# Projection stage of a fused recurrent-attention layer: the square of queries and keys split over ScalarE and GpSimd, with a new order of work on every engine

## The diff under test

The square of the two query tiles goes to ACT as an activation right behind the last silu; POOL squares the two key tiles alone, and each has its own semaphore. The body of every engine is put in a new order. On DVE the statistics stand behind the last tap, and the first tap of the next supertile stands around the normalization. On PE the first projection of a supertile and the transposition of the small rows move to the end of the body. POOL's load of x comes first in the body, four supertiles ahead in place of five, and SP stores keys and values one step later.

```diff
@@ SP
             def body(X):
-                before2, here = shifted(X, -2), shifted(X, 0)
+                before2, before, here = shifted(X, -2), shifted(X, -1), shifted(X, 0)
+                if before:
+                    store_kv(before)
                 if before2:
                     store_scale(before2)
                 if here:
                     store_xnT(here)
                     store_qk(here)
                     store_diag(here)
-                    store_kv(here)
@@ POOL
-            def square(X):
+            def square_k(X):
                 n, b, u = X
                 since(pool, rows_ready, n)
                 pool.wait_ge(act_ready, n * 3 + 2)
-                pool.tensor_tensor(sq[:, :, :], qkvT[u][:, 0:4, :], qkvT[u][:, 0:4, :], ALU.mult)\
-                    .then_inc(sq_ready, 1)
+                pool.tensor_tensor(sq[:, 2:4, :], qkvT[u][:, 2:4, :], qkvT[u][:, 2:4, :], ALU.mult)\
+                    .then_inc(sq_k_ready, 1)
 
             def body(X):
-                before, here, ahead3, ahead5 = shifted(X, -1), shifted(X, 0), shifted(X, 3), shifted(X, 5)
+                before, here, ahead3, ahead4 = shifted(X, -1), shifted(X, 0), shifted(X, 3), shifted(X, 4)
+                if ahead4:
+                    load_x(ahead4)
+                if here:
+                    square_k(here)
                 if ahead3:
                     rstd_of(ahead3)
-                if here:
-                    square(here)
-                if ahead5:
-                    load_x(ahead5)
                 if before:
                     norms(before)
@@ DVE
                 if here:
-                    convolve(here, 0, 0, 3)
-                if ahead3:
-                    statistics(ahead3)
+                    convolve(here, 1, 0, 3)
+                if ahead:
+                    halo(ahead)
                 if here:
-                    convolve(here, 0, 3, NM)
-                    convolve(here, 1, 0, 3)
+                    convolve(here, 1, 3, NM)
+                    convolve(here, 2, 0, 2)
                 if before:
                     take_small(before)
                 if here:
-                    convolve(here, 1, 3, NM)
-                if ahead:
-                    halo(ahead)
-                if here:
-                    convolve(here, 2, 0, 2)
                     convolve(here, 2, 2, 4)
+                    convolve(here, 2, 4, NM)
+                if ahead3:
+                    statistics(ahead3)
                 if before:
                     scalars(before)
-                if here:
-                    convolve(here, 2, 4, NM)
+                if ahead:
+                    convolve(ahead, 0, 0, 3)
                 if ahead3:
                     normalize(ahead3)
+                if ahead:
+                    convolve(ahead, 0, 3, NM)
@@ ACT
+            def square_q(X):
+                n, b, u = X
+                since(act, rows_ready, n)
+                act.wait_ge(act_ready, n * 3 + 1)
+                act.activation(sq[:, 0:2, :], qkvT[u][:, 0:2, :], ACT.Square).then_inc(sq_q_ready, 1)
...
+                if here:
+                    silu(here, 0)
                 if ahead:
-                    evacuate_proj(ahead, 0)
+                    evacuate_proj(ahead, 1)
+                if here:
+                    silu(here, 1)
                 if before:
                     tanh_of(before)
                 if ahead:
-                    evacuate_proj(ahead, 1)
                     evacuate_proj(ahead, 2)
                 if here:
-                    silu(here, 0)
-                    silu(here, 1)
+                    silu(here, 2)
+                    square_q(here)
                 if ahead:
                     evacuate_proj(ahead, 3)
                 if here:
-                    silu(here, 2)
+                    copy_kv(here, 0)
+                    copy_gram(here)
                 if ahead:
                     evacuate_proj(ahead, 4)
+                    evacuate_proj(ahead, 5)
+                if ahead2:
+                    evacuate_x(ahead2, 0)
                 if here:
-                    copy_gram(here)
-                    copy_kv(here, 0)
                     copy_kv(here, 1)
-                if ahead:
-                    evacuate_proj(ahead, 5)
-                if here:
                     copy_kv(here, 2)
                 if ahead2:
-                    evacuate_x(ahead2, 0)
+                    evacuate_x(ahead2, 1)
+                if here:
+                    copy_kv(here, 3)
                 if before:
                     take_scales(before)
                 if here:
                     take_rows(here)
                 if ahead2:
-                    evacuate_x(ahead2, 1)
-                if here:
-                    copy_kv(here, 3)
+                    evacuate_proj(ahead2, 0)
@@ PE
-                if before:
-                    turn_small(before)
                 if ahead:
-                    project(ahead, 0)
                     project(ahead, 1)
                     project(ahead, 2)
                     project(ahead, 3)
-                    project(ahead, 4)
-                if before:
-                    turn_scales(before)
                 if here:
                     gram_blocks(here)
                 if ahead:
-                    project(ahead, 5)
+                    project(ahead, 4)
+                if here:
+                    turn_kv(here, 0)
                 if ahead2:
                     turn_x(ahead2, 0)
+                if ahead:
+                    project(ahead, 5)
                 if here:
-                    turn_kv(here, 0)
+                    rows(here)
                     turn_kv(here, 1)
                     turn_kv(here, 2)
-                    rows(here)
+                if before:
+                    turn_scales(before)
+                if ahead2:
+                    turn_x(ahead2, 1)
+                if here:
                     turn_kv(here, 3)
                 if ahead2:
-                    turn_x(ahead2, 1)
+                    project(ahead2, 0)
+                if here:
+                    turn_small(here)
```

More of the change, by code:

```diff
@@ L148, in phase_project @@
         act_ready = sem("act_ready")
-        sq_ready = sem("sq_ready")
+        sq_q_ready = sem("sq_q_ready")
+        sq_k_ready = sem("sq_k_ready")
         kv_turned = sem("kv_turned")
@@ L501, in silu @@
                     since(act, gram_ready, n - 1)
-                    since(act, sq_ready, n - 1)
+                    since(act, sq_k_ready, n - 1)
                     since(act, stored_qkT[u], 16 * b)
@@ L626, in rows @@
                 pe.wait_ge(gram_free, n + 1)
-                pe.wait_ge(sq_ready, n + 1)
+                pe.wait_ge(sq_q_ready, n + 1)
+                pe.wait_ge(sq_k_ready, n + 1)
                 pe.sem_inc(waits_passed, 1)
```

## The program it belongs to

```python
xn = _layernorm(x, axis=-1)
q_in = silu(causal_dwconv(xn @ Wq, wq_conv))   # 4 taps for each channel
k_in = silu(causal_dwconv(xn @ Wk, wk_conv))
v_in = silu(causal_dwconv(xn @ Wv, wv_conv))
beta = sigmoid(xn @ Wb)
# later, in the delta rule:
q = q * rsqrt(sum(q * q, -1) + 1e-06)           # for each head
k = k * rsqrt(sum(k * k, -1) + 1e-06)
kb @ swapaxes(k)                                # in blocks of 32 tokens
```

## Where the time went without the edit

| | |
|---|---|
| time, median of 3 | 2767.89 us (2763.1 to 2774.56) |
| the profiled execution: its time / its span | 2778.78 us / 2777.1 us |
| busy share of the span: PE, DVE, ACT, POOL | 87%, 79%, 54%, 67% |
| granted TensorE clock, mean | 0.939 of full speed |
| the 18 taps (L399), 576 instructions | 434.8 us, 817 ns each |
| the square (L321), 32 instructions | 126.8 us, 3961 ns each |
| projections (L593), 768 matmuls | 350.5 us, 607 ns each, idle before them 1.4 us |

### Its profile

One profiled execution on the slowest core, in us unless ns is written; L12 is line 12 of the kernel. 1 busy time (PEld: TensorE's weight loads), 2 busy tenths in 40 slices (PEclk: granted clock), 3 DMA queues, 4 the chain that ended last, 5 costly groups with the idle time before them and its releaser, 6 DMA issues.

```text
span 2777.1 us, 73564 instructions
## 1 busy us (share of the span) xinstructions
PE 2426.0 (87%) x22820; PEld 1805.7 (65%) x22820; DVE 2197.3 (79%) x5766; ACT 1503.1 (54%) x3973; POOL 1863.4 (67%) x1494
## 2 busy tenths in 40 slices
PE   4989999995187755899999999999999999999996
PEld 2544544443177755677777777777777777777774
DVE  5899999995975997367777778777787777777774
ACT  3767777774044323345565555655556555565552
POOL 2565666655888870267777777777777777777775
PEclk9999999997589977589999999999999999999996
DMA  9555555555999976334444444444444444444431
GB/s 333 176 172 171 174 172 177 181 168 168 278 254 285 257 199 185 78 72 102 95 103 108 99 99 95 102 108 101 98 94 102 108 104 96 93 102 108 106 87 38
DMA packets 643090, 391.99 MB, mean 141 GB/s; under 512 B 425209, under 2 KB 591810, under 8 KB 636866
## 3 DMA queue, kind: packets, MB, share of 16 engines
q1 hardware_dynamic: 613458, 332.03, 45.5%
q10 hardware_dynamic: 22704, 34.75, 3.7%
q0 software_dynamic: 6848, 24.24, 3.0%
HBM read 239.14 MB, written 151.78 MB: 141 GB/s over the span
## 4 chain that ended last, share of the span: by engine, by line
PE 50%; DVE 4%; issue 3%; ACT 2%; POOL 1%; SPq 0%; DVEq 0%; DMA 0%; POOLq 0%; ACTq 0%
PE rec_bank L1954 6%; PE rec_bank L1895 5%; PE rec_bank L1987 5%; PE rec_bank L1997 4%; PE rec_bank L2030 4%; PE rec_bank L1936 3%; PE rec_bank L1966 3%; PE rec_bank L2032 3%; PE rec_bank L2079 2%; PE rec_bank L2021 2%; PE rec_bank L1941 2%; PE rec_bank L1976 2%; ACT resid L1761 2%; PE rec_bank L1925 1%; PE rec_bank L1912 1%
## 5 line engine op out<-in xcount | busy, mean ns | idle before, releaser
L399 DVE SCALAR_TENSOR_TENSOR acc<-pre,taps,acc 128x512 f32<-128x512 f32 x576 | 434.8, 817 | 5.4 <-ACT acc L494 5.2
L906 PE MATMUL mix_bank<-chan,toep 128*128 128x128 f32 x1024 | 223.7, 303 | 158.2 <-ACT short L857 65.2
L593 PE MATMUL bank<-xnT,w_qkv 128*128 128x512 f32 x768 | 350.5, 607 | 1.4 <-ACT xnT L484 1.4
L1375 POOL TENSOR_TENSOR roots<-ssq,half_exp 128x24 f32<-128x24 f32 x64 | 278.0, 4343 | 20.7 <-DVE ssq L1496 20.7
L906 PEld LDWEIGHTS mix_bank<-chan,toep 128*128 128x128 f32 x1024 | 169.0, 207 | 165.8 <-issue 118.4
L1761 ACT ACTIVATE resid<-rec_bank 64x256 f32<-64x256 f32 x256 | 97.0, 379 | 328.4 <-PE rec_bank L1954 323.1
L321 POOL TENSOR_TENSOR sq<-qkvT 128x2048 f32<-128x2048 f32 x32 | 126.8, 3961 | 204.4 <-ACT qkvT L505 204.4
L593 PEld LDWEIGHTS bank<-xnT,w_qkv 128*128 128x128 f32 x768 | 142.4, 192 | 160.1 <-issue 110.5
L1355 POOL TENSOR_TENSOR mixed<-short,w_short 128x512 f32<-128x512 f32 x64 | 66.8, 1044 | 241.3 <-DVE w_short L1617 241.3
L846 ACT ACTIVATE chan<-time_buf 128x512 f32<-128x512 f32 x64 | 70.6, 1106 | 273.6 <-PE mix_bank L907 128.2
L907 PE MATMUL mix_bank<-chan,toep 128*72 128x112 f32 x1024 | 193.9, 273 | 0.0
(11 more groups left out here) (218 smaller groups left out, 7052.6 us busy)
## 6 DMA issues: line engine op xcount, KB each, us to landing
toep<-pad_d SPq DMA_DIRECT2D x256, 200.0 KB, 6.2
qkT_d<-qkvT SPq DMA_DIRECT2D x32, 1024.0 KB, 4.1
qkT<-qkT_d SPq DMA_DIRECT2D x64, 512.0 KB, 3.8
pad_d<-pad SPq DMA_DIRECT2D x2, 8448.0 KB, 41.0
xin<-in_x POOLq DMA_DIRECT2D x32, 512.0 KB, 4.6
xnT_d<-xnT SPq DMA_DIRECT2D x32, 512.0 KB, 3.4
v_d<-v_tok SPq DMA_DIRECT2D x32, 512.0 KB, 2.7
k_d<-k_tok SPq DMA_DIRECT2D x32, 512.0 KB, 3.6
```

Source lines behind the costliest of these rows:

```text
L399: dve.scalar_tensor_tensor(acc[u][:, m, :], pre[u][:, m, j:j + ST], taps[:, m, j:j + 1], acc[u][:, m, :], ALU.mult, ALU.add).then_inc(tap_ ...
L593: ins = pe.matmul(proj_bank[m % 2][:, :], w_qkv[:, c, m * P:(m + 1) * P], xnT[u][:, c, :], start=(c == 0), stop=(c == CD - 1))
L906: pe.matmul(sums, toep[t][:, c, kind, 0:P], chan[u][:, c, :], start=True, stop=True)
L1375: pool.tensor_tensor(roots[:, 0:3, :], ssq[:, 0:3, :], half_exp[:, 0:3, :], ALU.pow)\
```

## Expected

Once most of DVE's stop went, PE was to bound the projection stage at 17.6 us per supertile: 1.1 us on 31 supertiles, 35 us, less perhaps 2 us of drain, giving 2735 us, range 2715 to 2760.

## On the chip

Faster: a run takes 1.7% less time than it did.

The changed kernel takes 2722.56 us (median of 4 runs, 2714.97 to 2726.94) against 2767.72 us, a ratio of 0.9833 with a 95% interval of 0.9814 to 0.9853: 45 us faster. The profiled executions differ by more, 2777.1 against 2713.3 us of span, since the one of before was above its median. In them the first loads of the second stage (SP's toep) are issued at 681.80 us before and at 640.18 us after, so the projection stage itself gave 41.6 us; the rest of the 63.8 us between these two executions lies in stages whose code is the same.

What follows compares the result with a forecast made beforehand.

Steps and rivals of the forecast that it cites:

- The stop itself: Projection stage: a 2048-wide square on POOL stops two-input DVE instructions about 3.35 us; half remains, statistics run beside it.
- PE later waits for what DVE was to deliver: Projection stage: after POOL's square stops DVE for about 3.35 us, PE waits for DVE's late results.
- 1.1 us on 31 supertiles: Projection stage: supertile falls from 18.73 us to 17.6 us, 35 us in all; first square taken at 81.47 us.
- In stretches without a stop: Projection stage: PE is busy 19.33 us in 20 there, so its period becomes 17.3/0.967 = 17.9 us at worst.
- DVE's need: DVE per supertile: about 17.4 - 3.35 us plus a few tenths, some 14.5 us.
- DVE's stop goes, then PE is the limit: Projection stage: most of the 3.35 us stop goes, leaving PE with unchanged 17.3 us of work; period taken as 17.6 us.
- The strongest rival: Projection stage: fixed interleaving makes PE wait once more per supertile, 1.2 us or more, ending at 2775 us; slower 0.06.
- The small terms: ScalarE gains about 1.1 us on a load near 14 us; the stage's longer drain gives back perhaps 2 us.

## Looking back

### Why the prediction was right in its number, and what in it was wrong

The forecast was 2735 us and the time is 2722.56 us. It had the direction, a gain of 33 us of the 45 us, and one of the two causes. That the number came so near is in part luck: the cause that it named is worth about 21 us by itself, and the forecast put 35 us on it.

**The cause as measured.** The gain has two parts. The first is the stop of DVE by POOL's square of 2048 elements per partition. With the square split between ACT and POOL in the old order the kernel took 0.9924 of the time before, and with only 4 of 512 columns squared in the old order 0.9926: about 0.75%, 21 us. The second is the new order. It takes the kernel with 4 columns squared from 0.9926 to 0.9835, about 25 us, and the kernel with the whole square on POOL from 1 to 0.9899, 28 us. In us per supertile: 19.48 before, 18.7 with the stops gone, 18.05 with the new order too.

**The stop itself: right.** The prediction read from two passes of the normalization (1.66 and 5.01 us for four instructions) that a square on POOL holds up DVE instructions with two inputs, and expected the statistics to run beside one. Both hold: after the change every normalization instruction takes 468 to 485 ns and the statistics keep their 1.40 us beside the key square. The Trainium skill, SBUF — State Buffer, "Who interferes with whom", says the same: a VectorE instruction with two SBUF inputs contends with a GpSimd instruction that reads SBUF, one with a single input outside the 2-port modes does not. It also names `tensor_scalar` as one that can enter a 2-port mode and so contend; this case's trace agrees, since the small `tensor_scalar` behind the statistics grew from 118 to 947 ns and ended with the key square, and took 2.13 us with the whole square there.

**"PE later waits for what DVE was to deliver": right, but only for some of the squares.** In the old order the place where a stop of about 3.35 us fell decided what it cost. On the last two taps it held up the last silu by up to 3.20 us and PE's transposes by 1.65 us, and that supertile took 20.9 to 22.6 us, as after seven of the 25 squares from the sixth to the 30th. After the others it took 18.3 to 19.1 us. With 4 columns squared in the old order all of these took 18.5 to 18.7 us. So the average loss is 0.8 us (19.48 against 18.68 us) and not the whole stop.

**"1.1 us on 31 supertiles": mis-sized.** The prediction took the square at 81.47 us as the first of 32. It is the second; the first stands at 51.12 us. The 24.04 us of idle time in the row itself, against 4 to 6 us in the two others, was a sign of an unfinished start-up. The supertile was thus 19.48 us and not 18.73, and PE's busy time in it about 166.12/180 x 19.48 = 18.0 us and not 17.3. The forecast period of 17.6 us came out as 18.05. Both ends were too low, by 0.75 and 0.45 us, and their errors partly cancelled: 1.1 us was forecast, 1.43 us measured.

**"In stretches without a stop" PE is busy 19.33 of 20 us: misread.** That stretch, 110 to 130 us, holds a square (118.39 to 122.24 us) and a full stop. The kernel before, timeline of DVE:

```profile
118.70 5.01 DVE L378 SCALAR_TENSOR_TENSOR xn<-xin,mv,rstd 128x256 f32<-128x256 f32 x4
```

PE was that busy although DVE was stopped, because the stop fell on the normalization. The row showed how little such a stop costs, not what PE does without one.

**DVE's need, "some 14.5 us": mis-sized.** After the change DVE is busy 166.66/180 x 18.05 = 16.7 us in a supertile. The starting value was 167.49/180 x 19.48 = 18.1 us and not 17.4, 0.8 us of the stop is left, and not every square had stopped DVE for 3.35 us: where the square itself had to wait, DVE lost only 1.5 us (5.55 us for six taps in place of 4.03). The forecast did not suffer, since PE stayed the busier engine.

**"DVE's stop goes, then PE is the limit": only true with the new order.** The prediction gave the whole gain to the removed stop and treated the order as a few tenths and a risk. With no stop in the old order a supertile still took 18.62 us. There PE's transposes waited for ACT to empty banks, and the 24 transposes of a supertile took 3.98 us of PE's time from start to start against 3.17 us in the new order. The weight loads waited for banks in front of three projections per supertile too, but the projections kept their 0.43 us each, so that cost nothing. That the breaks at the transposes are the 0.6 us between the orders is read from the timelines; no run closed them one by one. Also PE's busy time per supertile is no constant: 18.0 us before and 175.03/180 x 18.05 = 17.6 us after for the same matmuls. Four transposes in an unbroken row overlap and move PE on by 0.43 us, while four behind a wait keep it busy for 0.66 us. A busy share near 97% was no proof that PE had no more to give.

**PE as the limit after the change: supported.** With both squares cut to 4 columns in the new order the time stayed at 0.9835 and the supertile at 17.93 and 18.01 us, so what is left of the stop (0.8 us) and the query square on ACT (1.07 us) cost nothing, and PE is busy 19.75 of 20 us. No run made PE's own work shorter, so this limit is supported and not shown. It is not the only thing near its bound. With the whole square on POOL DVE filled up at 18.15 us, and the way over ACT and the taps is nearly as long: in the changed kernel the taps that feed the first silu end at 327.87 us and that silu starts at 327.91 us with no idle time ahead of it.

**The strongest rival, one more wait of PE from the fixed interleaving, 2775 us: did not occur, but its mechanism is real.** Moving only the statistics, 1.9 us of DVE, in between the taps that the first silu waits for brought the kernel to 0.9961 and the supertile to 19.21 us, with PE waiting for a bank up to 0.9 us. With the squares cut to 4 columns beside it was 0.997, so the square has no part in this. The place behind the last tap is right mainly because nothing waits for those 1.9 us there. The prediction named this danger but did not follow the place of each piece through the order, so it could not tell that this order was safe from it.

**The small terms: right.** ACT was put at 14 + 1.1 us and is busy 147.82/180 x 18.05 = 14.8 us. The end of the stage, from the last square to the first loads of the second stage, grew from 19.7 to 21.3 us, so it gave back 1.7 us where 2 us were forecast.

### What to carry to other kernels

Measure a loop's period between two iterations whose numbers are certain, and distrust a first row with a much longer wait in it. When two engines contend, look for the floor that the program order sets before giving the whole gain to the contention: take the contention away (a square of 4 columns) and see what is left. Ask of each stop which instruction it falls on: here the same 3.35 us cost over 2 us on the last taps and a few tenths on the normalization. In a software pipeline, put work that no other engine waits for, here the statistics, behind the last instruction that others do wait for. Put other matmuls between two transposes that use the same PSUM bank, and count a wait of a weight load as lost only where the matmuls behind it start late.

### What the hardware showed beyond that

In these traces a waiting POOL instruction is not let in between two DVE instructions of a series. In the old order with 4 columns squared a square of 16 elements per partition, 0.2 us of work, took 2.06 us. This kernel, timeline of POOL and then of DVE:

```profile
306.97 2.06 POOL L322 TENSOR_TENSOR sq<-qkvT 128x16 f32<-128x16 f32 x1 [8.43 <-ACT qkvT L506]
```

```profile
306.89 2.07 DVE L400 SCALAR_TENSOR_TENSOR acc<-pre,taps,acc 128x512 f32<-128x512 f32 x3
308.87 1.40 DVE L368 BATCH_NORM_STATS2 bn<-xin 128x6 f32<-128x256 f32 x4
```

The square began during the first of three taps and ended about 0.15 us after the statistics had begun at 308.87 us, so it sat through all three. In the kernel before this happened to the long square too (5.69 us at 219.47 us against 3.60 us). Which of the two engines waits thus hangs on a few tenths of a microsecond in the start: with the split square in the old order the square that began 0.08 us after the three taps waited for them (3.74 us), and the one that began 0.26 us ahead of them held them up (3.70 us in place of 2.07).
